# A state-space scan on one core: the four fractional turns of a step in one place on POOL, and second magnitudes beside the sines on ACT

## What was changed

On POOL, the four parts of a step's fractional turns are all made two steps ahead, part u behind pair 2u+1. Before, parts 1 to 3 were made one place earlier, and part 0 behind the last pair of the step before. The turn that the prologue made for step 2 goes. On ACT, the phase scaling of part 1 goes behind the decays 4 and 5; the first magnitude goes behind decay 6; both phase operations of part 2 go behind decay 7, the state and the held B and C rows; the second magnitude goes behind the decays 0 and 1 of the next step, right ahead of the sines. The number of operations is unchanged.

```diff
@@ gpsimd step
                     if g % 2:
-                        if g < NG - 1 and t + 2 < T:
-                            turns(t + 2, p, g // 2 + 1)
-                        if g == NG - 1 and t + 3 < T:
-                            turns(t + 3, 1 - p, 0)
+                        if t + 2 < T:
+                            turns(t + 2, p, g // 2)
                         for b in range(BATCH):
                             stage_u(t, p, g // 2, b)
             for s in range(2):
                 for u in range(NQ):
                     turns(s, s, u)
-            turns(2, 0, 0)
@@ scalar step
                     turned(t - 1, 2)
                     turned(t - 1, 3)
-                if ahead:
-                    in_turns(t + 3, (k + 3) % NB, 1)
                 decays(t, 4)
                 decays(t, 5)
                 if ahead:
+                    in_turns(t + 3, (k + 3) % NB, 1)
                     whole_turns(t + 3, (k + 3) % NB, 1)
+                decays(t, 6)
                 if t + 2 < T:
                     magnitude(t + 2, p, 0)
-                decays(t, 6)
-                if ahead:
-                    in_turns(t + 3, (k + 3) % NB, 2)
                 decays(t, 7)
-                if ahead:
-                    whole_turns(t + 3, (k + 3) % NB, 2)
                 if 2 <= t < LAST + 2:
                     state(t - 2)
                 if k == NB - 1 and t + 1 < T:
                     held_bc(c + 1)
+                if ahead:
+                    in_turns(t + 3, (k + 3) % NB, 2)
+                    whole_turns(t + 3, (k + 3) % NB, 2)
                 if t < LAST:
                     turned(t, 0)
-                if t + 2 < T:
-                    magnitude(t + 2, p, 1)
                 if t + 1 < T:
                     decays(t + 1, 0)
                     decays(t + 1, 1)
                 if t + 2 < T:
+                    magnitude(t + 2, p, 1)
                     sines(t + 2, p)
```

## The computation

```python
def _rope(v, phi):
    v1, v2 = (v[..., 0::2], v[..., 1::2])
    c, s = (jnp.cos(phi), jnp.sin(phi))
    r1 = v1 * c - v2 * s
    r2 = v1 * s + v2 * c
    return jnp.stack([r1, r2], axis=-1).reshape(v.shape)
...
phi = jnp.cumsum(dt, axis=1)[..., None] * rope_freqs
Bh = _rope(Bh, phi)
Ch = _rope(Ch, phi)
...
def step(h, inp):
    a_t, u_t, b_t, c_t = inp
    h = a_t[..., None, None] * h + u_t[..., None] * b_t[:, :, None, :]
    y = jnp.einsum('bhpn,bhn->bhp', h, c_t)
    return (h, y)
```

## The kernel as it stood

| | before |
|---|---|
| median of three runs | 2977.25 us |
| profiled execution, its own time | 2990.1 us |
| its span | 2988.2 us |
| mean granted TensorE clock | 0.867 of full |
| a stretch of the scan, 400 to 1600 us of the span | 1200 us |
| DVE busy in it | 1048.83 us |
| ACT busy in it | 991.89 us |
| PE busy in it | 927.41 us |
| POOL busy in it | 886.58 us |

### One profiled run, no edit

The page is one execution under the profiler, slowest core; times in us unless marked ns, Lnnn a source line. Parts: engine busy times, 40 slices in busy tenths (PEclk is TensorE's granted clock), DMA queues, the critical chain, the costliest instruction groups (busy, mean ns, idle before and its releaser), DMA issues. The chain is left out here.

```text
span 2988.2 us, 63411 instructions
## 1 busy us (share of the span) xinstructions
PE 2247.6 (75%) x19953; PEld 1651.9 (55%) x19954; DVE 1957.2 (65%) x5279; ACT 1539.1 (52%) x3098; POOL 1452.5 (49%) x2255
## 2 busy tenths in 40 slices
PE   7882777877777777877777288878488857767887
PEld 4551555555555555554555277766344435546887
DVE  3443898988889889888889223336432227765676
ACT  3445888888888787878886011125311112222222
POOL 2224777777777777777677100014311124433444
PEclk8875898898999988888898689888799988888898
DMA  4656666666666665656665723234322223331111
GB/s 120 180 159 159 149 164 152 161 156 162 152 161 157 160 157 148 158 147 156 159 153 138 217 89 102 88 99 141 110 69 68 70 73 101 112 95 49 45 42 36
DMA packets 303154, 374.46 MB, mean 125 GB/s; under 512 B 54116, under 2 KB 242854, under 8 KB 302438
## 3 DMA queue, kind: packets, MB, share of 16 engines
q1 hardware_dynamic: 286358, 331.96, 42.4%
q0 software_dynamic: 9872, 27.28, 2.7%
q10 hardware_dynamic: 6688, 12.23, 1.3%
HBM read 151.03 MB, written 86.05 MB: 79 GB/s over the span
## 5 line engine op out<-in xcount | busy, mean ns | idle before, releaser
L690 PE MATMUL p_ps_sc<-p_CR,p_BR 64*128 64x128 f32 x4096 | 342.8, 313 | 181.8 <-DVE p_M L946 159.9
L609 POOL TENSOR_TENSOR p_CR<-p_pc 128x256 f32<-128x256 f32 x512 | 373.2, 729 | 128.4 <-DVE p_pc L933 101.9
L690 PEld LDWEIGHTS p_ps_sc<-p_CR,p_BR 64*128 64x128 f32 x4096 | 291.3, 213 | 241.6 <-issue 216.7
L823 ACT ACTIVATE p_D<-p_ps_x 128x512 f32<-128x512 f32 x512 | 289.4, 592 | 236.9 <-PE p_ps_x L656 236.5
L613 POOL TENSOR_TENSOR p_BR<-p_pb 128x256 f32<-128x256 f32 x512 | 373.1, 729 | 25.5
L933 DVE SCALAR_TENSOR_TENSOR p_pc<-p_ps_c,p_beta,p_cs 128x256 f32<-128x256 f32 x512 | 243.7, 476 | 150.8 <-DMA p_sn<-p_tr_s 132.9
L946 DVE TENSOR_TENSOR p_M<-p_ps_sc,p_D 128x512 f32<-128x512 f32 x512 | 328.2, 682 | 11.6 <-PE p_ps_sc L690 10.6
L600 POOL TENSOR_TENSOR p_tr_s<-p_xt,p_mg 128x256 f32<-128x256 f32 x256 | 186.5, 729 | 224.8 <-DMA p_sn<-p_tr_s 195.4
L705 PE MATMUL p_ps_y<-p_M,p_uexp 128*32 128x128 f32 x4096 | 291.5, 296 | 2.9 <-ACT p_D L823 2.5
L705 PEld LDWEIGHTS p_ps_y<-p_M,p_uexp 128*32 128x32 f32 x4096 | 230.2, 119 | 44.2 <-issue 31.9
L933 DVE SCALAR_TENSOR_TENSOR p_pc<-p_ps_c,p_beta,p_sn 128x256 f32<-128x256 f32 x512 | 243.3, 475 | 0.0
(11 more groups left out here) (276 smaller groups left out, 5442.3 us busy)
## 6 DMA issues: line engine op xcount, KB each, us to landing
p_cs<-p_tr_c SPq DMA_DIRECT2D x512, 128.0 KB, 2.4
p_sn<-p_tr_s SPq DMA_DIRECT2D x512, 128.0 KB, 2.4
p_phib<-scratch_phi SPq DMA_DIRECT2D x256, 128.0 KB, 3.1
p_x<-scratch_rt SPq DMA_DIRECT2D x72, 128.0 KB, 2.0
scratch_ro<-p_o POOLq DMA_DIRECT2D x72, 128.0 KB, 2.0
p_xT<-in_xT SPq DMA_DIRECT2D x64, 128.0 KB, 3.1
scratch_u<-p_u SPq DMA_DIRECT2D x16, 512.0 KB, 3.8
scratch_wu<-p_wu SPq DMA_DIRECT2D x16, 512.0 KB, 5.0
```

The source lines that it names most:

```text
L609: e.tensor_tensor(CR[:, p, g, :], pc[:, g % 2, 0, :], pc[:, g % 2, 1, :], ALU.add).then_inc(S["rotC"], 1)
L690: m = e.matmul(sc_ps[half][:, (g * 2 + b) * L:(g * 2 + b + 1) * L], BR[half * 64:half * 64 + 64, p, 2 * q + g, b * L:(b + 1) * L], CR[half ...
L823: e.activation(D[:, n, :], x_ps[i % 2][:, :], ACT.Exp).then_inc(S["x_ok"], 1)
```

## On the chip

The edit cost 0.88% of the run time.

The kernel after took 3008.06 us, median of 20 runs (2998.89 to 3020.32), against 2982.44 us (2969.36 to 2996.77, 20 runs) before: ratio 1.0088, 95% interval 1.0071 to 1.0106. The change costs 0.9%.

What follows compares the result with a forecast made beforehand. The prediction took SP's nearly unbroken DMA queue to bound the scan, about 20.3 us of a 21.8 us step. With 10 us back, about as much lost and that train unchanged, it forecast 2978 us, range 2945 to 3008.

Steps and rivals of the forecast that it cites:

- POOL's wait of 181.9 us is almost all off the path: Scan, POOL: removing its 181.9 us wait saves at most 10 us, since its next sum must wait for the widening anyway.
- the sum: Whole kernel: 10 us back, about as much lost to later cosines, the train of DMAs unchanged, giving 2978 us.
- On ACT nothing is added, and the moved magnitude only makes the cosines up to 0.6 us late, for about 10 us: Scan, ACT: 618 ns magnitude ahead of the sines; SP's waits for cosines growing from 9 to 15 steps would cost 10 us.
- State and held rows come up to 0.9 us earlier: Scan, ACT: the state and held rows would come up to 0.9 us earlier after the change.
- The queue's train of DMAs is unchanged, and with it the time: Scan, SP's queue: its train of 19.1 us per step, phase loads through widening, stays, so the kernel takes 2978 us.
- The two ways to end on another side: Slower, 3055 us, through later sines; or faster, about 2925 us, through POOL's freedom; chances beyond 1%: slower 0.12, faster 0.14.
- Late sines and the new state: Scan, SP's queue: late by 0.6 us in most of 64 steps, 2 x 38 us, 3055 us; slower by over 1%: 0.12.
- POOL's freedom: Scan, DVE: keeps half its 99.1 us wait for widened sines, about 2925 us; faster by over 1%: 0.14.

## Review

### Why the prediction was wrong

The prediction was 2978 us, no change, within 2945 to 3008; the kernel got slower by 0.9%, to 3008.06 us, just outside. By how little it lies outside is chance: the kernel before measured 2977.25 us over three executions and 2982.44 over 20. The change of some 26 us, forecast as 1, is not.

**The main cause.** ACT's new order makes it late at decays 2 to 5 of each step, and through them TensorE's new state. ACT's new order alone gave a ratio of 1.0088, all of the loss. The second magnitude, 0.62 us, stood in a gap in which ACT waited for TensorE. It now stands in the chain between the decays 0 and 1 and the decays 2 and 3, where sines, a turned B, phase operations and two table loads of 1.28 us already follow one another. The two phase operations of part 2, 1.4 us, stood ahead of the state's copy, where they filled ACT's wait for TensorE, and now stand behind it: ACT waits 23.7 us in 1200 us for the state, was 5.7, and only then works on them. With that, turned B of part 0, for which TensorE waits before it makes the next exponents, ends 22.7 us after a step's first product, was 21.0; TensorE waits 116.1 us for turned B, was 78.0. Decay 3 ends 12.51 us after a step's first product, was 11.77, and the new state at 19.01 us, was 18.11. DVE stands still for it: over 56 steps 24.9 us ahead of the products with decays, were 5.7, and 40.0 us ahead of the state update, were 28.1, together 31 us. The queue too waits longer for the new state before it may go on to the loads of the next step, 45.0 us in 1200, was 36.3. About 24 us of DVE's 31 are given back where it waits for its next step's products (89.9 us, were 114.2); the rest of the 12.6 us by which the scan grew is mostly DVE's being busy, 1070 us in these steps, was 1064. That a place in the order and not an amount of work is at fault was shown by a fruitless operation of 0.62 us added to a kernel with the magnitude in its old place (0.9977): in the gap the ratio was 1.0002, ahead of the sines 1.0080, behind the sines 1.0095. The magnitude alone put back brought the kernel to 0.9977, no slower than before, but not by the chain alone: by the traces the new state still started 0.42 us later than before in steps at 2.4 GHz and 0.33 us in those at 1.2 GHz, while the early held rows and a higher granted clock (0.877, was 0.861) made up for it.

**POOL's wait of 181.9 us is almost all off the path: right.** With POOL's turns alone changed the kernel took 2978.78 us, ratio 0.9992 (0.9962 to 1.0022). The gain of up to 10 us that the sum took for it is within that noise and was not seen. POOL's wait moved to its next sum, which waits for DVE: 251.6 us, was 82.8.

**On ACT nothing is added, and the moved magnitude only makes the cosines up to 0.6 us late, for about 10 us: this step failed.** It looked at one reader of the move, the sines, and through them at the queue's wait for the cosines. That wait did grow, from 8.0 to 20.5 us, but it is not the main cause: with the 0.62 us behind the sines the queue waited 9.9 us for the cosines, and the kernel was still 0.95% slower. The sum put at nothing what the move does to the operations behind the sines, down to decays 2 to 5 and the new state. Decay 3 was ready on average 0.69 us before DVE's product read it, and 0.5 to 0.6 us in three of four steps; a move of 0.62 us, and what the phase operations of part 2 added, use that up. After the change 0.31 us are left, and the product comes within 0.15 us of the decay's end in 31 of 56 steps, where it was 8. The cosines, too, were late by more than the 0.6 us foreseen: 5.98 us after a step's first product, were 4.55, since turned B of part 0 and with it the decays 0 and 1 came 0.9 us later, and the magnitude's 0.6 us are added to that.

**State and held rows come up to 0.9 us earlier: half right.** The held rows, copied in every fourth step, came 0.9 us earlier, and DVE waited for them 3.4 us in 1200, was 14.9. The step that ends where these rows are read took 20.07 us, was 20.66, some 8 us over 14 of them. The state came 0.9 us earlier in those steps alone; in the others it came 0.6 to 0.9 us later, since ACT waited for TensorE to transpose it.

**The queue's train of DMAs is unchanged, and with it the time: half right.** The widening still sets the steps with the loads of the B and C rows: such a step took 25.7 us before and after and hid the loss. The two kinds of step that have neither these loads nor the held rows showed it: they grew from 19.81 to 20.77 us and from 20.58 to 21.12 us. With the train at 19.1 us, the chain over ACT was close behind the queue in them. The four kinds together, 14 steps of each, give the 12.6 us by which the scan of the two traces differs.

**The two ways to end on another side: neither came.** Late sines and the new state were to cost the queue 38 us each; its waits grew by 12.5 and 8.7 us in 1200. POOL's freedom was to save DVE half of its 99.1 us; with POOL's turns alone changed it still waited 87.3 us, and no time was gained.

**What stays open.** How the loss splits between the waits of DVE and the longer waits of the queue was not separated: both follow the new state. Phase operations moved behind the turned B gave a new state no later than after the change (18.93 against 19.01 us) and a ratio of 1.0128, so the new state's time does not order the slowest kernels. TensorE's clock moves with the order as well: the mean granted clock of the runs was 0.866 before, 0.861 after, 0.877 with the magnitude put back, 0.875 with the fruitless operation in the gap, all means over stretches at 1.2 and 2.4 GHz. Within one kernel the slower runs are mostly those with a lower mean: in 30 runs of the kernel before, a mean 0.01 lower went with about 20 us more, in the 20 runs of the kernel after with about 14 us. By these slopes, an estimate, a clock 0.016 higher goes with 22 to 32 us, as much as the 27.5 us that the magnitude put back gained on the kernel after. So the clock may carry much of that gain, and of the difference between the operation in the gap (0.875) and ahead of the sines (0.864); whether the clock made the runs faster or followed from the order was not separated. At equal clock the place still counts: with the operation ahead of the sines the new state started 0.31 us (at 2.4 GHz) and 0.35 us (at 1.2 GHz) later than with it in the gap. The clock can't carry the loss as a whole: the kernel with the operation ahead of the sines ran at 0.864, beside 0.865 for the kernel before, and lost 0.8%, and part 2's phase operations put back gave 0.875 and a loss of 0.3%. From before to after the clock fell by 0.005, which by the same slopes goes with 7 to 10 of the 26 us.

### What to carry to other kernels

An operation that fills a gap of its engine can be free there; moved a few places on it delays what stands behind it until the next gap. Before moving it, follow the engine's order to that gap, and for each operation on the way ask how long its result lies ready before its reader takes it: here 0.5 to 0.7 us at decay 3, against a move of 0.62 us. Look at all steps for this and not at one: the wait of 0.98 us ahead of decay 2 that one step shows was missing in 37 of 56. A long wait of an engine off the path, like POOL's 181.9 us, is no promise: here its removal was worth nothing, and the reordering on ACT that came with it cost 0.9%.

### What the runs showed of the hardware

A change between the exponential and the sine on ACT cost 1.28 us of table load and nothing visible beside it: the load began at 1009.10 us of the span after, right behind an operation that ended at 1009.09, and the next one began at 1010.40. The Trainium skill, "ScalarE: Activation LUTs", section "What ACT_TABLE_LOAD costs", gives about 1283 ns for the load, which this trace bears out, and a drain of about 1380 ns with it, which this trace does not show; the measurement decides. By the load alone, the two of each step are 2.6 us of ACT's chain.

TensorE's speed showed its granted clock: the 16 matmuls that make the new state of a step took 1.07 us at 2.4 GHz and about 1.9 us at 1.2 GHz. DVE's waits for them lay nearly all in the steps at 1.2 GHz, 27 of 28 us before the change.
